# A first LayerNorm spread among the tiles of a weight-preparation loop, in a transformer layer on eight cores

## The chip, the cores and the metric

The kernel runs on all 8 cores of one Trainium2 chip, each with 2 of the 16 sequences and its own copy of the weight preparation. The metric is the device time of the slowest core, in microseconds.

## The reference

One layer: attention with normalised q and k between LayerNorms, then a feed-forward block whose weights are quantised to -1, 0, 1 by the mean of their absolute values. Cut to what matters here:

```python
def _weight_quant(w):
    scale = 1.0 / jnp.clip(jnp.mean(jnp.abs(w)), 1e-05)
    wq = jnp.clip(jnp.round(w * scale), -1.0, 1.0) / scale
    return w + jax.lax.stop_gradient(wq - w)
def _bitlinear(x, w):
    return jnp.einsum('bsi,oi->bso', _act_quant(x), _weight_quant(w))
gate = jax.nn.silu(_bitlinear(x, w_gate))          # w_gate, w_up: 4096 x 1024
up = _bitlinear(x, w_up)
ffn = lambda x: _bitlinear(gate * up, w_down)      # w_down: 1024 x 4096
...
x = x + _layernorm(attn(_layernorm(x)))            # x: 16 x 2048 x 1024
x = x + _layernorm(ffn(_layernorm(x)))
```

## The kernel before

The preparation reads `w_qk` (centred and stored as bf16), then all three feed-forward weights once for their mean absolute values (pass 1), then once more in 96 tiles of 128 x 1024 (pass 2): VectorE quantises a tile, TensorE transposes it in eight 128 x 128 blocks, ScalarE evicts the two halves from PSUM to one of two staging buffers, and GpSimd issues the store to HBM. A staging buffer is written again only when its last store has landed; loads run four slots ahead on the SyncE queue. After pass 2 comes the LayerNorm of the first sequence in 16 tiles of 128 x 1024: load on the same SyncE queue into the buffers that pass 2 used, statistics on VectorE, Ln and Exp on ScalarE, normalise on VectorE, transpose on TensorE, two evictions on ScalarE. A barrier of all engines follows, then the value projection, attention, output projection, the same for the second sequence, and the feed-forward blocks, which read the prepared weights. Each engine runs its instructions in program order, so the order in the text is the order on every engine.

Of the kernel before, what the change touches and what calls it, by code (L numbers as in the profile page):

```python
# [13 lines left out]
ALU = mybir.AluOpType  # L14
# [32 lines left out]
PW0 = 0  # L47
# [44 lines left out]
def build():  # L92
# [188 lines left out]
    for ic in range(8):  # L281
        sl = ic % 2
        w = [("pv", g_rd[ic - 2])] if ic >= 2 else []
        tok = DMA("y", lambda e, ic=ic, sl=sl: e.dma_start(pwf(sl),
                                                           wqk[ic * 128:(ic + 1) * 128, :]), w)
        OP("v", lambda e, sl=sl: e.reduce_sum(
            smal[:, 32:64], pwf(sl).rearrange("p (b j) -> p b j", j=64), AX.X),
           [tok, ("pv", P.n("pv"))], "pv")
        OP("v", lambda e: e.tensor_scalar(smal[:, 32:64], smal[:, 32:64], 1.0 / 64, None,
                                          ALU.mult), [("pv", P.n("pv"))], "pv")  # L290
        vme = P.n("pv")
        wst = [g_st[ic - 2]] if ic >= 2 else []
        for e2 in range(2):
            for half in range(2):
                def fprm(e, sl=sl, e2=e2, half=half):
                    i_ap = pwf(sl).rearrange("p (pp e h j) -> p pp e h j",
                                             e=2, h=2, j=64)[:, :, e2, half, :]
                    o_ap = pwo(sl).rearrange("p (pp h e j) -> p pp h e j",
                                             h=2, e=2, j=64)[:, :, half, e2, :]
                    m_ap = smal[:, 32:64].rearrange("p (pp e h) -> p pp e h",  # L300
                                                    e=2, h=2)[:, :, e2, half]
                    m_ap = m_ap.unsqueeze(2).broadcast_to([128, 8, 64])
                    return e.tensor_tensor(o_ap, i_ap, m_ap, ALU.subtract)
                OP("v", fprm, [("pv", vme)] + wst, "pv")
        g_rd[ic] = P.n("pv")
        g_st[ic] = DMA("g", lambda e, ic=ic, sl=sl: e.dma_start(
            s_wqk[ic * 128:(ic + 1) * 128, :], pwo(sl)), [("pv", P.n("pv"))], queue="g")
    wqk_stoks = dict(g_st)
# [29 lines left out]
    for (name, w_hbm, dstb, nr, ncc) in wmeta:  # L338
        base = pcol[name]
        for idx in range(nr * ncc):  # L340
            rc, cc = divmod(idx, ncc)
            gi_, sl, tok = slot_load(
                w_hbm[rc * 128:(rc + 1) * 128, cc * 1024:(cc + 1) * 1024], "s", "s")
            OP("v", lambda e, sl=sl, co=base + idx: e.reduce_sum(
                smal[:, co:co + 1], w1f(sl), AX.X, apply_absolute_value=True), [tok], "pv")
            cons[gi_] = P.n("pv")
    for (name, w_hbm, dstb, nr, ncc) in wmeta:
        base = pcol[name]
        R, C = w_hbm.shape
# [13 lines left out]
           [("pv", P.n("pv"))], "pv")  # L363
        tokr = DMA("g", lambda e, d=swq[name]: e.dma_start(d[:], rrow[0:1, 0:128]),
                   [("pv", P.n("pv"))], queue="g")
        for e_ in ALL_ENG:
            P.pending.setdefault(e_, []).append(tokr)
        if name in ("wg", "wu"):
# [3 lines left out]
        else:  # L372
# [9 lines left out]
           [("pv", P.n("pv"))], "pv")  # L382
        tokc = DMA("g", lambda e, d=dstc: e.dma_start(d[:], rrow[0:1, 0:128]),
                   [("pv", P.n("pv"))], queue="g")
        for e_ in ALL_ENG:
            P.pending.setdefault(e_, []).append(tokc)
    evacv = {}
    trv = {}
    stok = {}
    p2i = [0]  # L390
    for (name, w_hbm, dstb, nr, ncc) in wmeta:
        for idx in range(nr * ncc):
            rc, cc = divmod(idx, ncc)
            gi_, sl, tok = slot_load(
                w_hbm[rc * 128:(rc + 1) * 128, cc * 1024:(cc + 1) * 1024], "y", "y")
            i2_ = p2i[0]
            p2i[0] += 1
            OP("v", lambda e, sl=sl, n_=name: e.tensor_scalar(
                i16d[0][:], w1f(sl), swq[n_][:], shiftW[:], ALU.mult, ALU.add), [tok], "pv")
            wp2 = [("pv", P.n("pv"))]  # L400
            if (i2_ - 4) in trv:
                wp2.append(("pt", trv[i2_ - 4]))
            OP("v", lambda e, sl=sl: e.tensor_scalar(
                p2o(sl), i16d[0][:], nshiftW[:], -1.0, ALU.add, ALU.max),
               wp2, "pv")
            OP("v", lambda e, sl=sl: e.tensor_scalar(
                p2o(sl), p2o(sl), 1.0, None, ALU.min), [("pv", P.n("pv"))], "pv")
            vq2 = P.n("pv")
            cons[gi_] = vq2
            poff = (i2_ % 2) * 512  # L410
            sl2 = i2_ % 2
            for jb in range(2):
                pb = pT if jb == 0 else pU
                wtr = [("pv", vq2)] if jb == 0 else []
                if jb == 0 and (i2_ - 2) in evacv:
                    wtr.append(("ps", evacv[i2_ - 2]))
                for j in range(4):
                    jj = jb * 4 + j
                    mm(pb[:, poff + j * 128: poff + (j + 1) * 128],
                       p2o(sl)[:, jj * 128:(jj + 1) * 128],  # L420
                       ident[:], True, True, wtr if j == 0 else ())
                ttx = P.n("pt")
                ws_ = [("pt", ttx)]
                if jb == 0 and sl2 in stok:
                    ws_.append(stok[sl2])
                OP("s", lambda e, jb=jb, pb=pb, sl2=sl2, poff=poff: e.activation(
                    ptst(sl2)[:, jb * 512:(jb + 1) * 512], pb[:, poff:poff + 512], AF.Copy),
                   ws_, "ps")
            evacv[i2_] = P.n("ps")
            trv[i2_] = P.n("pt")  # L430

            def fst(e, rc=rc, cc=cc, sl2=sl2, dstb=dstb):
                return e.dma_start(dstb(rc, cc),
                                   ptst(sl2).rearrange("p (a x) -> p a x", x=128))
            stok[sl2] = DMA("g", fst, [("ps", evacv[i2_])], queue="g")
    g_prep_v = P.n("pv")
    g_prep_ps = P.n("ps")
    prep_stoks = [stok[0], stok[1]]
    tap("mbias", lambda: mbias[:, :], [128, 1], F32)
    tap("shiftp", lambda: shiftp[:, :], [128, 1], F32)  # L440
    tap("iswg", lambda: iswg[:, :], [128, 1], F32)
# [2 lines left out]
    for s in range(SEQ):  # L444
        xs = x_in[s * L:(s + 1) * L, :]
        g_a1 = {}
        for tt in range(NT):
            sl = tt % 2
            if tt >= 2:
                w = [("pv", g_a1[tt - 2])]  # L450
            else:
                w = [("pv", g_prep_v)] if s == 0 else []
            tok = DMA("y", lambda e, sl=sl, src=xs[tt * 128:(tt + 1) * 128, :]: e.dma_start(
                wsB[:, sl * 1024:(sl + 1) * 1024], src), w)
            OP("v", lambda e, sl=sl: e.bn_stats(bn6[:, 0:6], wsB[:, sl * 1024:sl * 1024 + 512]),
               [tok], "pv")
            OP("v", lambda e, sl=sl: e.bn_stats(bn6[:, 6:12],
                                                wsB[:, sl * 1024 + 512:(sl + 1) * 1024]),
               [("pv", P.n("pv"))], "pv")
            OP("v", lambda e: e.bn_aggr(mv2[:, 0:2], bn6[:, 0:12]), [("pv", P.n("pv"))], "pv")  # L460
            OP("v", lambda e: e.tensor_scalar(mv2[:, 2:3], mv2[:, 1:2], 1.0, EPS_LN,
                                              ALU.mult, ALU.add), [("pv", P.n("pv"))], "pv")
            rsq(mv2[:, 3:4], mv2[:, 2:3], [("pv", P.n("pv"))])
            sv = P.n("ps")
            OP("v", lambda e, sl=sl: e.tensor_scalar(lnt(sl), wsB[:, sl * 1024:(sl + 1) * 1024],
                                                     mv2[:, 0:1], mv2[:, 3:4],
                                                     ALU.subtract, ALU.mult), [("ps", sv)], "pv")
            vln = P.n("pv")
            for jb in range(2):
                pb = pT if jb == 0 else pU  # L470
                for j in range(4):
                    ic = jb * 4 + j
                    wtr0 = [("pv", vln)]
                    if s == 0 and tt == 0 and jb == 0:
                        wtr0.append(("ps", g_prep_ps))
                    mm(pb[:, j * 128:(j + 1) * 128], lnt(sl)[:, ic * 128:(ic + 1) * 128],
                       ident[:], True, True, wtr0 if ic == 0 else ())
                tv = P.n("pt")
                def fev(e, tt=tt, jb=jb, pb=pb):
                    reg = big[:, LF0 + jb * 8192: LF0 + (jb + 1) * 8192]  # L480
                    dst = reg.rearrange("p (a x) -> p a x", x=2048)[
                        :, :, tt * 128:(tt + 1) * 128]
                    return e.activation(dst, pb[:, 0:512].rearrange("p (a x) -> p a x", x=128),
                                        AF.Copy)
                OP("s", fev, [("pt", tv), ("ps", P.n("ps"))], "ps")
            g_a1[tt] = P.n("pv")
            if tt == 0:
                P.bar(("y",), COMPUTE_SEMS)
                tap("ln1f_t0_s%d" % s, lambda: big[:, LF0:LF0 + 128], [128, 128])
# [386 lines left out]
    for b in range(NB):  # L876
# [26 lines left out]
        for c in range(32):  # L903
# [6 lines left out]
            else:  # L910
                w = [("pt", P.n("pt"))]
                if c == 2:
                    w += prep_stoks
            t1 = DMA("y", lambda e, c=c, slw=slw: e.dma_start(
                wsA[:, slw * 2048: slw * 2048 + 1024], s_wg[c * 128:(c + 1) * 128, :]), w)
            t2 = DMA("y", lambda e, c=c, slw=slw: e.dma_start(
# [285 lines left out]
```

How the kernel before makes its waits and increments, by code:

```python
            def run(eng):  # L1158
                for (fn, waits, incs) in eng_ops[name]:
                    for (sn, val) in waits:
                        eng.wait_ge(sems[sn], val)
                    inst = fn(eng)
                    for (sn, k) in incs:
                        inst.then_inc(sems[sn], k)
                if name == "y":
                    for sn, v in dma_finals:
                        eng.wait_ge(sems[sn], v)
```

## Time and profile before

| | before |
|---|---|
| median of 2 runs | 5723.77 us (5719.96 to 5727.58) |
| profiled execution, its own time | 5725.83 us |
| its span, slowest core (core 3) | 5724.2 us |
| spans of the 8 cores | 5690.5 to 5724.2 us |
| busy share: PE, DVE, ACT, POOL | 61%, 43%, 28%, 8% |
| pass 2, about | 287 to 597 us of the span |
| first LayerNorm, about | 597 to 650 us |

The span runs from the first to the last instruction of the profiled core; the time is the whole execution's. A busy share is an average over stages with different limits, so it doesn't say what bounds a stage. PE is TensorE, DVE is VectorE, ACT is ScalarE, POOL is GpSimd and SP is SyncE; a trailing q marks an engine's queue of issues.

### The profile page before, as it was taken

How to read it: one execution, taken by the hardware profiler on the slowest of the kernel's cores; microseconds unless marked ns; L12 is line 12 of the kernel's file. 1: busy time of each engine (PE TensorE's matmuls, PEld its weight loads, DVE VectorE, ACT ScalarE, POOL GpSimd, SP SyncE). 2: the span in 40 equal slices, each digit the busy share in tenths (PEclk: the TensorE clock that was granted, in tenths of full speed). 3: DMA queues.
4: the chain of work that ended last, by engine and by line, in shares of the span. 5: the costliest groups of instructions: out<-in, count | busy, mean ns of one | idle time of the engine just before them, and what ended most of it. 6: DMA issues, size and time to landing. Idle time of an engine off the chain costs nothing.

```text
span 5724.2 us, 61134 instructions; the slowest of 8 cores (5690.5 to 5724.2 us)
## 1 busy us (share of the span) xinstructions
PE 3500.2 (61%) x14338; PEld 1415.9 (25%) x14338; DVE 2442.0 (43%) x4379; ACT 1614.9 (28%) x3110; POOL 440.5 (8%) x822
## 2 busy tenths in 40 slices
PE   0033357777776455777777548485858585858585
PEld 0022222222221122222222113131313132323231
DVE  6555312122121422221211165666666665666665
ACT  0033325444453022444445202020202020202020
POOL 0012000000002000000000201010101010101010
PEclk9999977777675776776777579797979796979797
DMA  7788300000000520000000145656566656665666
GB/s 227 213 265 245 93 9 7 6 7 6 6 7 3 138 73 5 7 6 6 9 8 3 24 129 173 216 182 219 178 220 177 216 182 206 188 209 190 208 188 209
DMA packets 305689, 667.18 MB, mean 117 GB/s; under 512 B 46280, under 2 KB 62664, under 8 KB 304328
## 3 DMA queue, kind: packets, MB, share of 16 engines
q1 hardware_dynamic: 236840, 469.87, 27.8%
q0 software_dynamic: 54688, 143.07, 7.3%
q10 hardware_dynamic: 13824, 50.34, 2.9%
q8 instruction: 139, 2.28, 0.2%
q14 instruction: 198, 1.62, 0.1%
HBM read 536.87 MB, written 130.02 MB: 117 GB/s over the span
## 4 chain that ended last, share of the span: by engine, by line
PE 28%; DVE 23%; ACT 16%; DMA 15%; issue 15%; DVEq 1%; POOL 1%; SPq 1%; ACTq 1%; POOLq 0%
PE pS L180 16%; PE pU L180 8%; ACT big L644 6%; PE pT L180 4%; DVE wsB L947 3%; DVE ln2f L957 3%; DVE jF L934 3%; ACT ln2f L955 3%; ACT jF L938 3%; DMA wsB<-s_t 3%; DVE jF L1081 2%; DVE i16a L1084 2%; DMA l_all<-rrow 1%; DMA s_wg<-wsA 1%; DMA s_wu<-wsA 1%
## 5 line engine op out<-in xcount | busy, mean ns | idle before, releaser
L180 PE MATMUL pS<-big,wsA 128*128 128x512 bf16 x4096 | 945.9, 385 | 128.1 <-DVE ln2f L957 96.2
L180 PE MATMUL pU<-big 128*65 128x512 bf16 x1280 | 574.2, 499 | 370.9 <-ACT big L644 345.3
L180 PE MATMUL pS<-wsA,big 128*128 128x512 bf16 x2048 | 564.2, 426 | 384.5 <-DVE big L1089 291.3
L180 PEld LDWEIGHTS pS<-big,wsA 128*128 128x128 bf16 x4096 | 388.4, 99 | 683.7 <-issue 275.9
L180 PE MATMUL pS<-wqk,big 128*128 128x256 bf16 x2048 | 397.3, 376 | 136.6 <-DVE qkbuf L608 88.0
L644 ACT ACTIVATE big<-pT,mbias 128x512 bf16<-128x512 f32 x640 | 411.2, 686 | 222.4 <-PE pS L180 123.9
L573 DVE TENSOR_REDUCE statq<-big 128x8 f32<-128x512 bf16 x128 | 87.6, 684 | 888.6 <-ACT big L565 702.5
L644 ACT ACTIVATE big<-pS,mbias 128x512 bf16<-128x512 f32 x640 | 413.0, 693 | 20.4 <-PE pS L180 20.4
L185 ACT ACTIVATE mv<-mv 128x1 f32<-128x1 f32 x128 | 25.9, 202 | 1283.1 <-DVE mv L809 478.9
L180 PEld LDWEIGHTS pS<-wsA,big 128*128 128x128 bf16 x2048 | 196.4, 105 | 737.2 <-issue 608.8
L180 PEld LDWEIGHTS pU<-big 128*65 128x65 bf16 x1280 | 158.0, 123 | 813.7 <-issue 804.6
L180 PE MATMUL pT<-ident,wsA 128*128 128x128 bf16 x384 | 56.2, 300 | 476.9 <-DMA wsB<-wg 276.1
L180 PEld LDWEIGHTS pS<-wqk,big 128*128 128x128 bf16 x2048 | 261.0, 132 | 265.4 <-issue 175.1
L565 ACT ACTIVATE big<-pS 128x256 bf16<-128x256 f32 x256 | 98.3, 384 | 686.8 <-PE pS L180 641.5
L180 PE MATMUL pT<-qkbuf 64*128 64x512 bf16 x640 | 272.1, 480 | 20.1 <-DVE qkbuf L608 20.0
L938 ACT ACTIVATE jF<-jF 128x512 f32<-128x512 f32 x256 | 161.4, 630 | 432.4 <-DVE jF L934 432.3
L608 DVE TENSOR_SCALAR qkbuf<-pS,sQ,bQ 128x256 bf16<-128x256 f32 x128 | 69.6, 544 | 495.8 <-PE pS L180 495.8
L180 PE MATMUL pS<-qkbuf 64*128 64x512 bf16 x640 | 270.8, 477 | 0.0
L957 DVE TENSOR_TENSOR ln2f<-ln2f 128x512 f32<-128x512 f32 x256 | 177.0, 691 | 211.5 <-ACT ln2f L955 211.5
L955 ACT ACTIVATE ln2f<-wsB 128x512 f32<-128x512 f32 x256 | 161.5, 631 | 263.2 <-DVE wsB L947 263.2
L682 POOL DMA_DIRECT2D l_all<-rrow x128 | 62.9, 491 | 2152.8 <-ACT rrow L680 1474.2
L947 DVE TENSOR_TENSOR wsB<-jF 128x512 f32<-128x512 f32 x256 | 177.0, 692 | 105.6 <-ACT jF L938 105.2
(172 smaller groups left out, 3967.1 us busy)
## 6 DMA issues: line engine op xcount, KB each, us to landing
wsA<-s_wd SPq DMA_DIRECT2D x512, 256.0 KB, 5.0
wsA<-s_wg SPq DMA_DIRECT2D x256, 256.0 KB, 3.8
wsA<-s_wu SPq DMA_DIRECT2D x256, 256.0 KB, 4.1
s_t<-wsB POOLq DMA_DIRECT2D x256, 256.0 KB, 2.8
wsB<-s_t SPq DMA_DIRECT2D x256, 256.0 KB, 4.7
wsB<-x_in SPq DMA_DIRECT2D x64, 512.0 KB, 3.8
wsB<-s_x SPq DMA_DIRECT2D x64, 512.0 KB, 4.7
wsB<-wg ACTq DMA_DIRECT2D x32, 512.0 KB, 5.8
```

Of the source, the lines that this page charges most:

```text
L180: e.matmul(o, l, r, start=a, stop=b, tile_position=t_, skip_group_check=True),
L565: OP("s", lambda e, tj=tj, slots=slots: e.activation(junkA[:, tj * 256:(tj + 1) * 256], slots[tj], AF.Square), [("pt", tprj), ("ps", P.n(" ...
L573: OP("v", lambda e: e.reduce_sum(statq[:, 0:8], junkA[:, 0:512].rearrange("p (b j) -> p b j", j=64), AX.X), [("ps", ssq)], "pv")
L608: e.tensor_scalar(buf[:, par * 2048 + ttg * 512 + hf * 256: par * 2048 + ttg * 512 + (hf + 1) * 256], pS[:, cls * 512:cls * 512 + 256], sc ...
L644: OP("s", lambda e, pb=pb, e2=e2, cc=cc: e.activation(pbuf(e2)[:, cc * 512:(cc + 1) * 512], pb[:, cc * 512:(cc + 1) * 512], AF.Exp, bias=m ...
L934: OP("v", lambda e, pb=pb: e.tensor_tensor(jF32[:, 0:512], pb[:, 0:512], crepf[:, 0:512], ALU.mult), wcm, "pv")
L938: OP("s", lambda e: e.activation(jF32[:, 0:512], jF32[:, 0:512], AF.Silu), [("pv", vg1)], "ps")
L947: OP("v", lambda e, slt=slt: e.tensor_tensor(tw(slt), jF32[:, 0:512], jF32[:, 512:1024], ALU.mult), wtw, "pv")
L955: OP("s", lambda e, slt=slt, c=c: e.activation(sqb(c), tw(slt), AF.Square), wsq, "ps")
L957: OP("v", lambda e, c=c: e.tensor_tensor(ln2f[:, 0:512], ln2f[:, 0:512], sqb(c), ALU.max), [("ps", P.n("ps"))], "pv")
L1081: OP("v", lambda e, slt=slt, jh=jh: e.tensor_tensor(jF32[:, jh:jh + 512], tw(slt), crepf[:, 1024:1536], ALU.mult), [tql], "pv")
L1084: OP("v", lambda e, sl2=sl2, jh=jh: e.tensor_scalar(i16d[sl2][:, 0:512], jF32[:, jh:jh + 512], 1.0, shiftp[:], ALU.mult, ALU.add), [("pv", ...
```

## The change

The body of pass 2 becomes a function for each tile, and the functions are called from the LayerNorm loop of the first sequence: LayerNorm tile 0, weight tiles 0 to 5, LayerNorm tile 1, weight tiles 6 to 11, and so on. The LayerNorm's x tiles of the first sequence are loaded into four slots in the part of `big` that `w_qk` was staged in, in place of two slots of `wsB`. The LayerNorm transposes go to `pS` in place of `pT` and `pU`; a weight tile's two halves go both to `pT` or both to `pU`, by the parity of the tile. Each eviction of a weight tile waits for ScalarE's previous instruction to complete. The SyncE barrier after LayerNorm tile 0 is now passed after weight tile 5. The quantisation waits for the scales' transfers by name.

```diff
+        g_wqk_pwf = P.n("pv")
...
-    for (name, w_hbm, dstb, nr, ncc) in wmeta:
-        for idx in range(nr * ncc):
-            rc, cc = divmod(idx, ncc)
-            gi_, sl, tok = slot_load(...)
...
+            def emit_tile(name=name, w_hbm=w_hbm, dstb=dstb, rc=rc, cc=cc):
+                gi_, sl, tok = slot_load(
+                    w_hbm[rc * 128:(rc + 1) * 128, cc * 1024:(cc + 1) * 1024], "y", "y")
...
+                   [tok] + scale_toks[name], "pv")
...
-            poff = (i2_ % 2) * 512
+                pb2 = pT if i2_ % 2 == 0 else pU
...
-                pb = pT if jb == 0 else pU
...
-                ws_ = [("pt", ttx)]
+                    ws_ = [("pt", ttx), ("ps", P.n("ps"))]
                     if jb == 0 and sl2 in stok:
                         ws_.append(stok[sl2])
...
+            pass2_tiles.append(emit_tile)
...
         for tt in range(NT):
-            sl = tt % 2
-            if tt >= 2:
-                w = [("pv", g_a1[tt - 2])]
+            if s == 0:
+                xstg = bigf(PW0 + (tt % 4) * 2048, 1024)
+                if tt >= 4:
+                    w = [("pv", g_a1[tt - 4])]
+                else:
+                    w = [("pv", g_wqk_pwf)]
             else:
-                w = [("pv", g_prep_v)] if s == 0 else []
+                xstg = wsB[:, (tt % 2) * 1024:(tt % 2 + 1) * 1024]
+                w = [("pv", g_a1[tt - 2])] if tt >= 2 else []
...
             for jb in range(2):
-                pb = pT if jb == 0 else pU
...
-                    mm(pb[:, j * 128:(j + 1) * 128], lnt(sl)[:, ic * 128:(ic + 1) * 128],
+                    mm(pS[:, jb * 512 + j * 128: jb * 512 + (j + 1) * 128],
+                       lnt(sl)[:, ic * 128:(ic + 1) * 128],
...
             g_a1[tt] = P.n("pv")
+            if s == 0:
+                for fn in pass2_tiles[6 * tt: 6 * (tt + 1)]:
+                    fn()
             if tt == 0:
                 P.bar(("y",), COMPUTE_SEMS)
```

## Rows read from the trace of the kernel before

**Rows 1.** Windows of core 3: pass 2, then the LayerNorm alone (length; busy us by engine)

```profile
287.00:590.00 303.00, 96.30 (x765) 74.05 (x766) 160.87 (x292) 101.74 (x188) 61.91 (x93) 1.00 0.82 248
...
602.00:648.00 46.00, 11.46 (x92) 8.89 (x93) 30.55 (x61) 17.43 (x46) 0.00 (x0) 1.00 0.45 148
```

**Rows 2.** Timeline within pass 2 (start us, us, engine, line; idle before and releaser)

```profile
441.34 0.60 ACT L426 ACTIVATE wsA<-pT 128x512 bf16<-128x512 f32 x1 [2.40 <-DMA s_wu<-wsA]
...
441.84 0.59 ACT L426 ACTIVATE wsA<-pU 128x512 bf16<-128x512 f32 x1
...
443.02 0.54 POOL L433 DMA_DIRECT2D s_wu<-wsA  x1 [2.95 <-ACT wsA L426]
...
444.39 0.60 ACT L426 ACTIVATE wsA<-pT 128x512 bf16<-128x512 f32 x1 [1.96 <-DMA s_wu<-wsA]
```

**Rows 3.** Chain of waits within pass 2 (start us, us, what)

```profile
443.02 4.10 DMA s_wu<-wsA
```

**Rows 4.** Instruction groups, 585 to 660 us (busy, mean ns; idle before, releasers)

```profile
L465 DVE TENSOR_SCALAR big<-wsB,mv 128x1024 bf16<-128x1024 f32 x16 | 13.0, 812 | 17.4 <-ACT mv L187 17.4
```

More of the change, by code:

```diff
@@ L346, in build @@
             cons[gi_] = P.n("pv")
+    scale_toks = {}
     for (name, w_hbm, dstb, nr, ncc) in wmeta:
@@ L365, in build @@
                    [("pv", P.n("pv"))], queue="g")
+        scale_toks.setdefault(name, []).append(tokr)
         for e_ in ALL_ENG:
@@ L384, in build @@
                    [("pv", P.n("pv"))], queue="g")
+        scale_toks.setdefault(name, []).append(tokc)
         for e_ in ALL_ENG:
@@ L390, in build @@
     p2i = [0]
+    pass2_tiles = []
     for (name, w_hbm, dstb, nr, ncc) in wmeta:
@@ L393, in build @@
             rc, cc = divmod(idx, ncc)
[L394 to L409, printed above, removed]
-            poff = (i2_ % 2) * 512
-            sl2 = i2_ % 2
-            for jb in range(2):
-                pb = pT if jb == 0 else pU
[L414 to L422, printed above, removed]
-                ws_ = [("pt", ttx)]
[L424 to L438, printed above, removed]
+            def emit_tile(name=name, w_hbm=w_hbm, dstb=dstb, rc=rc, cc=cc):
+                gi_, sl, tok = slot_load(
+                    w_hbm[rc * 128:(rc + 1) * 128, cc * 1024:(cc + 1) * 1024], "y", "y")
+                i2_ = p2i[0]
+                p2i[0] += 1
+                OP("v", lambda e, sl=sl, n_=name: e.tensor_scalar(
+                    i16d[0][:], w1f(sl), swq[n_][:], shiftW[:], ALU.mult, ALU.add),
+                   [tok] + scale_toks[name], "pv")
+                wp2 = [("pv", P.n("pv"))]
+                if (i2_ - 4) in trv:
+                    wp2.append(("pt", trv[i2_ - 4]))
+                OP("v", lambda e, sl=sl: e.tensor_scalar(
+                    p2o(sl), i16d[0][:], nshiftW[:], -1.0, ALU.add, ALU.max),
+                   wp2, "pv")
+                OP("v", lambda e, sl=sl: e.tensor_scalar(
+                    p2o(sl), p2o(sl), 1.0, None, ALU.min), [("pv", P.n("pv"))], "pv")
+                vq2 = P.n("pv")
+                cons[gi_] = vq2
+                pb2 = pT if i2_ % 2 == 0 else pU
+                sl2 = i2_ % 2
+                for jb in range(2):
+                    wtr = [("pv", vq2)] if jb == 0 else []
+                    if jb == 0 and (i2_ - 2) in evacv:
+                        wtr.append(("ps", evacv[i2_ - 2]))
+                    for j in range(4):
+                        jj = jb * 4 + j
+                        mm(pb2[:, jb * 512 + j * 128: jb * 512 + (j + 1) * 128],
+                           p2o(sl)[:, jj * 128:(jj + 1) * 128],
+                           ident[:], True, True, wtr if j == 0 else ())
+                    ttx = P.n("pt")
+                    ws_ = [("pt", ttx), ("ps", P.n("ps"))]
+                    if jb == 0 and sl2 in stok:
+                        ws_.append(stok[sl2])
+                    OP("s", lambda e, jb=jb, pb2=pb2, sl2=sl2: e.activation(
+                        ptst(sl2)[:, jb * 512:(jb + 1) * 512], pb2[:, jb * 512:(jb + 1) * 512],
+                        AF.Copy), ws_, "ps")
+                evacv[i2_] = P.n("ps")
+                trv[i2_] = P.n("pt")
+                def fst(e, rc=rc, cc=cc, sl2=sl2, dstb=dstb):
+                    return e.dma_start(dstb(rc, cc),
+                                       ptst(sl2).rearrange("p (a x) -> p a x", x=128))
+                stok[sl2] = DMA("g", fst, [("ps", evacv[i2_])], queue="g")
@@ L447, in build @@
         for tt in range(NT):
-            sl = tt % 2
-            if tt >= 2:
-                w = [("pv", g_a1[tt - 2])]
-            else:
-                w = [("pv", g_prep_v)] if s == 0 else []
-            tok = DMA("y", lambda e, sl=sl, src=xs[tt * 128:(tt + 1) * 128, :]: e.dma_start(
-                wsB[:, sl * 1024:(sl + 1) * 1024], src), w)
-            OP("v", lambda e, sl=sl: e.bn_stats(bn6[:, 0:6], wsB[:, sl * 1024:sl * 1024 + 512]),
+            if s == 0:
[4 more added lines that the diff above has]
+                    w = [("pv", g_wqk_pwf)]
+            else:
+                xstg = wsB[:, (tt % 2) * 1024:(tt % 2 + 1) * 1024]
+                w = [("pv", g_a1[tt - 2])] if tt >= 2 else []
+            tok = DMA("y", lambda e, xstg=xstg, src=xs[tt * 128:(tt + 1) * 128, :]:
+                      e.dma_start(xstg, src), w)
+            OP("v", lambda e, xstg=xstg: e.bn_stats(bn6[:, 0:6], xstg[:, 0:512]),
                [tok], "pv")
-            OP("v", lambda e, sl=sl: e.bn_stats(bn6[:, 6:12],
-                                                wsB[:, sl * 1024 + 512:(sl + 1) * 1024]),
+            OP("v", lambda e, xstg=xstg: e.bn_stats(bn6[:, 6:12], xstg[:, 512:1024]),
                [("pv", P.n("pv"))], "pv")
@@ L464, in build, with fev @@
             sv = P.n("ps")
-            OP("v", lambda e, sl=sl: e.tensor_scalar(lnt(sl), wsB[:, sl * 1024:(sl + 1) * 1024],
-                                                     mv2[:, 0:1], mv2[:, 3:4],
-                                                     ALU.subtract, ALU.mult), [("ps", sv)], "pv")
+            sl = tt % 2
+            OP("v", lambda e, sl=sl, xstg=xstg: e.tensor_scalar(lnt(sl), xstg,
+                                                                mv2[:, 0:1], mv2[:, 3:4],
+                                                                ALU.subtract, ALU.mult),
+               [("ps", sv)], "pv")
             vln = P.n("pv")
             for jb in range(2):
-                pb = pT if jb == 0 else pU
                 for j in range(4):
                     ic = jb * 4 + j
-                    wtr0 = [("pv", vln)]
-                    if s == 0 and tt == 0 and jb == 0:
-                        wtr0.append(("ps", g_prep_ps))
-                    mm(pb[:, j * 128:(j + 1) * 128], lnt(sl)[:, ic * 128:(ic + 1) * 128],
-                       ident[:], True, True, wtr0 if ic == 0 else ())
+                    mm(pS[:, jb * 512 + j * 128: jb * 512 + (j + 1) * 128],
+                       lnt(sl)[:, ic * 128:(ic + 1) * 128],
+                       ident[:], True, True, [("pv", vln)] if ic == 0 else ())
                 tv = P.n("pt")
-                def fev(e, tt=tt, jb=jb, pb=pb):
+                def fev(e, tt=tt, jb=jb):
                     reg = big[:, LF0 + jb * 8192: LF0 + (jb + 1) * 8192]
@@ L482, in fev @@
                         :, :, tt * 128:(tt + 1) * 128]
-                    return e.activation(dst, pb[:, 0:512].rearrange("p (a x) -> p a x", x=128),
-                                        AF.Copy)
+                    return e.activation(dst,
+                                        pS[:, jb * 512:jb * 512 + 512].rearrange(
+                                            "p (a x) -> p a x", x=128), AF.Copy)
                 OP("s", fev, [("pt", tv), ("ps", P.n("ps"))], "ps")
             g_a1[tt] = P.n("pv")
+            if s == 0:
+                for fn in pass2_tiles[6 * tt: 6 * (tt + 1)]:
+                    fn()
             if tt == 0:
@@ L912, in build @@
                 if c == 2:
-                    w += prep_stoks
+                    w += [stok[0], stok[1]]
             t1 = DMA("y", lambda e, c=c, slw=slw: e.dma_start(
```

## The prediction

> Where the change acts, the preparation is bound by neither DVE (160.87 of 303 us) nor ACT (101.74 of 303 us) [rows 1], but by the round trip of the stores of the transposed weights. ACT's first eviction of a tile begins only when the store from two tiles ago has landed; two evictions (1.09 us), 0.6 us until the GpSimd issue, and 4.10 us of store make about 6 us for two tiles, so 3.05 us a tile [rows 2, 3].
>
> The change removes the stretch after it: the first sequence's LayerNorm tiles stood alone for about 46 us, with DMA share 0.45 [rows 1], and are now spread among the 96 weight tiles, one before each six. If they hid entirely, the time would be 5723.8 - 46 = 5678 us. They will not. The normalisation waits for Ln and Exp, which stand on ACT behind the evictions of the tile before; then come the 0.81 us normalise [rows 4] and the next quantisation, about 1.7 us (160.87 / 96) [rows 1], and transposes before ACT can evict again. ACT's ordinary idle is 1.96 to 2.40 us [rows 2], so I estimate that each LayerNorm tile costs 1.5 us on the store chain: 16 x 1.5 = 24 us. The new wait between a tile's two evictions ends their overlap (starts 0.50 us apart, each 0.60 us [rows 2]), perhaps 0.15 us per round trip, 48 x 0.15 = 7 us. The SyncE barrier, now behind six weight tiles, drains the pipeline once: about 8 us, estimated from one store and a load of like length. Sum: -46 + 24 + 7 + 8 = -7 us; as ACT may catch up within a group of six, whose chain is two deep, I put it at -14 us.
>
> The strongest way to the other side: the x loads (about 8.4 MB, at 248 GB/s [rows 1] some 34 us) lengthen stores already running at DMA share 0.82; wholly unhidden on top of the 39 us of costs, that is -46 + 39 + 34, or 5751 us.
>
> I predict 5710 us, range 5682 to 5736 us. Chances: faster by over 2% 0.01, within 2% 0.98, slower by over 2% 0.01, since the whole stretch removed is 0.8% of the time.

## The result and the profile after

The change made the kernel slower.

| | before | changed |
|---|---|---|
| median time | 5727.18 us (5719.29 to 5736.99, 10 runs) | 5755.07 us (5739.76 to 5767.82, 11 runs) |
| ratio of the times, 95% interval | | 1.0048, 1.0035 to 1.0061 |
| profiled execution | 5725.83 us | 5772.22 us |
| spans of the 8 cores | 5690.5 to 5724.2 us | 5708.8 to 5770.6 us |

The ratios here and below are estimated from the single runs, without the few in which one die ran slower at a lower granted clock, so they need not equal the quotient of two medians, which are of all runs.

Every core issues its first weight store, its last one, and then, behind the barrier, the eight loads of `wv`. Means of the eight cores, read from each core's first and last start of those lines:

| mean of 8 cores, us of the span | before | changed |
|---|---|---|
| first weight store | 291.6 | 293.3 |
| last weight store | 590.9 | 670.8 |
| first load of `wv` | 658.5 | 675.5 |
| first store to first `wv` load | 366.9 | 382.2 |
| end of the span | 5710.4 | 5736.7 |

So the stretch behind the last store shrank from 67.6 to 4.7 us, which is 62.9 us gained. The stretch of the 96 weight tiles grew from 299.3 to 377.5 us, which is 78.2 us lost. From the first store to the first load of `wv`, the preparation is 15.3 us longer. The mean span is 26.3 us longer: 1.7 us of that stand ahead of the first store, and 9.2 us behind the first load of `wv`. The last section of the experiments comes back to those.

The marks come from rows such as these. One line of the kernel, core 3 of the kernel before (issue durations in ns, then first and last start in us): the last `s_wd` store and the first load of `wv`.

```profile
L433 POOL DMA_DIRECT2D s_wd<-wsA x32: 885/885/1127, 495.9 to 595.2; - x32
...
L499 POOL DMA_DIRECT2D big<-wv x16: 535/574/605, 663.0 to 2067.6; - x16
```

The same two lines of the changed kernel, core 3: the wait between them is nearly gone, but both come later.

```profile
L440 POOL DMA_DIRECT2D s_wd<-wsA x32: 885/885/1188, 557.4 to 680.8; - x32
...
L510 POOL DMA_DIRECT2D big<-wv x16: 532/566/599, 685.4 to 2092.9; - x16
```

A window of the changed kernel, core 3, 303 us of the mixed loop; the columns are those of [rows 1].

```profile
301.00:604.00 303.00, 88.34 (x700) 67.39 (x697) 155.33 (x288) 106.53 (x197) 48.58 (x75) 1.00 0.68 220
```

Against [rows 1], the DMA share fell from 0.82 to 0.68 and the rate from 248 to 220 GB/s, though there are now more bytes to move and more work to overlap. VectorE and TensorE are less busy; only ScalarE works a little more, 106.5 us for 101.7. The stretch is longer because everybody waits more. The timeline of the changed kernel, core 5, over two thirds of one group of six tiles, shows at what:

```profile
443.02 1.29 ACT L433 ACTIVATE wsA<-pU 128x512 bf16<-128x512 f32 x2
443.47 0.54 POOL L440 DMA_DIRECT2D s_wu<-wsA  x1 [4.48 <-ACT wsA L433]
444.20 0.20 ACT L185 ACTIVATE mv<-mv 128x1 f32<-128x1 f32 x1
444.49 0.20 ACT L187 ACTIVATE mv<-mv 128x1 f32<-128x1 f32 x1
444.80 0.81 DVE L474 TENSOR_SCALAR big<-big,mv 128x1024 bf16<-128x1024 f32 x1 [8.33 <-ACT mv L187]
...
445.53 0.81 DVE L405 TENSOR_SCALAR i16a<-wsB,swuq,shiftW 128x1024 int16<-128x1024 f32 x1
445.73 0.78 PEld L180 LDWEIGHTS pS<-ident,big 128*128 128x128 bf16 x8 [7.30 <-issue]
...
446.50 1.29 ACT L490 ACTIVATE big<-pS 128x512 bf16<-128x512 f32 x2 [1.80 <-PE pS L180]
...
447.67 2.25 SPq L334 DMA_DIRECT2D wsB<-wu  x2
...
448.58 1.29 ACT L433 ACTIVATE wsA<-pT 128x512 bf16<-128x512 f32 x2 [0.79 <-PE pT L180]
...
450.46 0.54 POOL L440 DMA_DIRECT2D s_wu<-wsA  x1 [4.73 <-ACT wsA L433]
...
451.50 6.53 SPq L334 DMA_DIRECT2D wsB<-wu  x4
...
457.61 1.29 ACT L433 ACTIVATE wsA<-pT 128x512 bf16<-128x512 f32 x2 [5.83 <-DMA s_wu<-wsA]
```

The evictions from 443.02 are those of the last weight tile before the LayerNorm tile. Ln and Exp start only behind them, at 444.20. VectorE had run ahead, finished its statistics and idled 8.33 us for the Exp. When it normalises at 444.80, nothing is left in the engines behind it: TensorE idled 7.30 us, and the next weight eviction starts at 448.58. No weight load was issued while VectorE stood, as no slot came free; from 447.67 on, six follow, and the next x load among them. The group row that answers [rows 4] is this one of the changed kernel, core 3 (busy, mean ns, idle before): 128.3 us of idle for 15 normalises, where it was 17.4 us for 16.

```profile
L474 DVE TENSOR_SCALAR big<-big,mv 128x1024 bf16<-128x1024 f32 x15 | 12.2, 812 | 128.3 <-ACT mv L187 128.3
```

The chain of waits of the same stretch (start us, us, what), core 5 of the changed kernel:

```profile
443.75 0.45 issue
444.20 0.20 ACT mv L185
444.49 0.21 ACT mv L187
...
444.80 0.82 DVE big L474
...
445.76 0.71 PE pS L180 x5
446.50 0.61 ACT big L490
447.19 0.61 ACT big L490
447.80 0.59 PE pT L180 x4
448.58 0.61 ACT wsA L433
449.27 0.61 ACT wsA L433
449.98 0.48 issue
450.46 7.06 DMA s_wu<-wsA
457.61 0.61 ACT wsA L433
```

Before, this chain was only stores, evictions and issues, as here on core 3 of the kernel before:

```profile
436.49 4.77 DMA s_wu<-wsA
...
441.84 0.60 ACT wsA L426
...
443.02 4.10 DMA s_wu<-wsA
...
447.70 0.60 ACT wsA L426
...
448.88 4.87 DMA s_wu<-wsA
```

Now some 4.4 us of Ln, Exp, normalise, transposes and LayerNorm evictions stand in it, from 444.20 to 448.58, and the store issued next, beside the burst of loads, took 7.06 us, where the three above took 4.10 to 4.87. The next group's Ln started at 467.68, so the group took 23.5 us; before, 299.3 / 96 x 6 = 18.7 us. Not every store became longer: the median of a core's 96 stores, from issue to landing, is 4.4 to 4.7 us before and 3.6 to 4.5 us now, but the longest store of a core took 6.4 to 7.3 us before and takes 8.8 to 11.7 us now. The Trainium skill, DMA: Bandwidth & Descriptors, section "Issuing engines are not separate DMA queues", says that transfers issued by different engines run on the same 16 DMA engines and interleave; the long stores beside the SyncE loads agree with it.

### The profile page after: what moved, and what is told of

Same layout as the page of the kernel before. It is cut to its first block, busy times and chain, and to the rows that moved or that the text cites. A ratio compares the mean times of both kernels' runs of the same rounds, so it can differ in the third digit from the quotient of the medians.

```text
span 5770.6 us, 61300 instructions; the slowest of 8 cores (5708.8 to 5770.6 us)
## 1 busy us (share of the span) xinstructions
PE 3505.7 (61%) x14121; PEld 1426.7 (25%) x14338; DVE 2444.2 (42%) x4379; ACT 1623.6 (28%) x3110; POOL 444.0 (8%) x822
## 4 chain that ended last, share of the span: by engine, by line
PE 31%; DVE 22%; ACT 16%; issue 14%; DMA 14%; DVEq 1%; POOL 1%; ACTq 1%; SPq 1%; POOLq 0%
PE pS L180 19%; PE pU L180 8%; ACT big L655 6%; PE pT L180 4%; DVE wsB L958 3%; DVE ln2f L968 3%; DVE jF L945 3%; ACT ln2f L966 2%; ACT jF L949 2%; DMA wsB<-s_t 2%; DVE jF L1092 2%; DVE i16a L1095 2%; DMA l_all<-rrow 2%; DMA s_wd<-wsA 1%; DMA s_wu<-wsA 1%
## 5 line engine op out<-in xcount | busy, mean ns | idle before, releaser
L180 PE MATMUL pS<-big,wsA 128*128 128x512 bf16 x4013 | 962.3, 393 | 124.3 <-DVE ln2f L968 86.8
L180 PE MATMUL pS<-ident,big 128*128 128x128 bf16 x768 | 100.7, 286 | 530.5 <-DMA wsB<-wg 282.8
L693 POOL DMA_DIRECT2D l_all<-rrow x128 | 62.9, 491 | 2155.2 <-ACT rrow L691 1479.5
```

The costliest lines, as they stand in the source:

```text
L180: e.matmul(o, l, r, start=a, stop=b, tile_position=t_, skip_group_check=True),
```

## Experiments

The four of this first part ran on one chip, where the kernel before took 5716.79 us (31 runs); the changed kernel itself was not run there. "Store to `wv`" is the mean of eight cores from the first weight store to the first `wv` load: 366.9 us before, 382.2 us changed.

| | median | ratio to before, 95% interval | store to `wv` | weight tiles |
|---|---|---|---|---|
| Ln and Exp three tiles earlier | 5714.99 us | 1.0005, 0.9987 to 1.0022 | 348.4 us | 343.6 us |
| wait between evictions taken out | 5732.01 us | 1.0029, 1.0012 to 1.0046 | 367.6 us | 362.9 us |
| order undone alone | 5728.14 us | 1.0018, 0.9999 to 1.0038 | 366.9 us | 301.2 us |
| 12 of 16 x loads left out | 5728.81 us | 1.0013, 0.9997 to 1.0028 | 357.7 us | 352.9 us |

### Ln and Exp three tiles earlier

`ln_stats` holds the x load, both `bn_stats`, `bn_aggr`, Ln and Exp of a tile.

```diff
+        def ln_stats(tt):
...
-                for fn in pass2_tiles[6 * tt: 6 * (tt + 1)]:
+                for fi, fn in enumerate(pass2_tiles[6 * tt: 6 * (tt + 1)]):
                     fn()
+                    if fi == 2 and tt + 1 < NT:
+                        ln_stats(tt + 1)
```

> Only the order is changed: the x load, statistics, Ln and Exp of the next LayerNorm tile stand behind the third weight tile of each group of six; normalise, transposes and evictions stay where they are. Theory A (head-of-line: VectorE, which runs up to three tiles ahead, sits about 8.3 to 8.7 us per LayerNorm tile waiting for an Exp that stands on ScalarE behind evictions; meanwhile no load slot comes free, and the burst of loads that follows stretches the next store to about 7 us): VectorE's idle before the normalise falls under 2 us, a group of six tiles takes about 20 us in place of 23.4, preparation ends some 45 us earlier, 5755 falls to about 5708 us. Theory B (the added traffic of x lengthens the stores): the same bytes, so within 10 us of 5755. Theory C (the wait between a tile's two evictions and the SyncE barrier): within 10 us of 5755.

The time came to 5714.99 us, a ratio of 1.0005, and the preparation was 33.8 us shorter than the changed kernel's. Both are outside what theories B and C allow. Theory A missed inside, though: the preparation shrank by 33.8 us and not by 45, and VectorE's idle before the normalise did not fall under 2 us but stayed at about 7 us, as the waits of core 1 of this kernel show, 300 to 640 us (total, times, longest):

```profile
DVE big L482 <- ACT mv L187: 89.3, 13, 9.5
```

What changed is what stands behind VectorE meanwhile. Timeline of this kernel, core 1:

```profile
443.36 1.29 ACT L433 ACTIVATE wsA<-pT 128x512 bf16<-128x512 f32 x2 [2.81 <-DMA s_wu<-wsA]
444.54 0.19 ACT L185 ACTIVATE mv<-mv 128x1 f32<-128x1 f32 x1
444.75 0.78 PEld L180 LDWEIGHTS pT<-ident,wsA 128*128 128x128 bf16 x8 [3.32 <-issue]
...
444.82 0.20 ACT L187 ACTIVATE mv<-mv 128x1 f32<-128x1 f32 x1
445.13 0.81 DVE L482 TENSOR_SCALAR big<-big,mv 128x1024 bf16<-128x1024 f32 x1 [3.96 <-ACT mv L187]
...
448.24 1.29 ACT L433 ACTIVATE wsA<-pU 128x512 bf16<-128x512 f32 x2 [3.21 <-DMA s_wu<-wsA]
...
449.67 1.29 ACT L433 ACTIVATE wsA<-pT 128x512 bf16<-128x512 f32 x2
```

TensorE already transposes weights at 444.75, while VectorE still waits, and the eviction at 448.24 is held by a store and by nothing else, as before the change. So it is not VectorE's idle that costs, but that everything behind it runs dry. The run moved the x load and the statistics together with Ln and Exp, so their shares are not told apart; that VectorE still waited for the Exp speaks for the order on ScalarE. Windows of the same 280 us, core 1, first this kernel:

```profile
300.00:580.00 280.00, 86.69 (x704) 69.20 (x704) 162.89 (x298) 107.01 (x198) 52.50 (x75) 1.00 0.77 250
```

and the changed kernel of the last experiment below:

```profile
300.00:580.00 280.00, 80.05 (x634) 61.33 (x635) 141.26 (x262) 99.85 (x186) 43.65 (x70) 1.00 0.64 219
```

The rate is back at 250 GB/s from 219. Over the eight cores it is 239 to 252 GB/s here and 219 to 227 GB/s there.

### The wait between a tile's evictions taken out

```diff
-                    ws_ = [("pt", ttx), ("ps", P.n("ps"))]
+                    ws_ = [("pt", ttx)]
```

> Only the wait of each weight tile's eviction on ScalarE's own previous instruction is taken out. Before, the two evictions started 0.50 us apart, with the wait 0.69 us. Theory C (this wait is a main cost): a group of six comes back from 23.4 towards 19 us, the time to about 5730. Theory A: 0.19 us on two or three round trips per group of six, 16 groups, so 6 to 9 us, about 5748 us. Theory B: no difference.

The preparation shrank by 14.6 us. Timeline of this kernel, core 1: two evictions take 1.08 us together, where they took 1.29 us.

```profile
433.16 1.08 ACT L433 ACTIVATE wsA<-pT 128x512 bf16<-128x512 f32 x2 [5.88 <-DMA s_wu<-wsA]
```

That is 0.9 us a group, and in sum about twice the 6 to 9 us that theory A expected. 0.21 us for each of some four or five tiles a group would give that; which tiles of a group pay it wasn't counted. Not a main cause, but no trifle.

### The order undone alone

```diff
         g_a1 = {}
+        if s == 0:
+            for fn in pass2_tiles:
+                fn()
         for tt in range(NT):
...
-            if s == 0:
-                for fn in pass2_tiles[6 * tt: 6 * (tt + 1)]:
-                    fn()
```

> Everything of the change is kept except the interleaving: all 96 weight tiles are emitted first, then the 16 LayerNorm tiles (four x slots, pS, the wait between evictions, the parity of the tile's PSUM tensor all stay). Theory A: the time is that of the kernel before plus 48 x 0.19 = 9 us for the wait between evictions, minus some 4 us for x tiles loaded ahead: about 5732 us. Theory B: x traffic no longer meets the stores, so about the same 5732. Theory C: the costs of the wait stay, so 5745 to 5755 us.

The preparation took 366.9 us, exactly the kernel before's, with the weight tiles at 301.2 us for 299.3: the wait between evictions costs about 2 us here, where ScalarE waits for the store anyway. All of the 15.3 us comes with the order, and theory C falls. The time is another matter. The ratio, 1.0018 with an interval that touches 1, is not told from the expected 1.001, but the mean span of the eight cores, over all runs, was 5708.1 us in the 10 runs of this kernel and 5698.0 us in the 31 runs of the kernel before. So about 10 us came with the change's other edits, and the preparation from the first store on doesn't hold them.

### Twelve x loads left out

```diff
+            if s == 0 and tt >= 4:
+                wld = [("pv", P.n("pv"))]
+            else:
+                tok = DMA("y", ...)
+                wld = [tok]
```

> Of the first sequence's 16 x loads the last 12 are left out, and the LayerNorm works on what the four slots hold: the computation lacks the x of tiles 4 to 15 there. Everything else is as in the changed kernel. Theory B (x traffic, 0.5 MB per group beside 4.5 MB of loads and stores, stretches the stores): the group of six falls from 23.4 to about 20 us and the time to about 5715 us. Theory A: the VectorE stall of 8 us and the burst of weight loads stay; at most 0.5 MB at 248 GB/s = 2 us per group could go, I expect 0.5 us, so 5745 to 5755 us. Theory C: about 5755 us.

Without these loads the LayerNorm of tiles 4 to 15 works on old x, so only the time of this kernel can be read. The preparation shrank by 24.5 us, between theory A's 8 and theory B's 40 or more. So theory B holds in part. Windows of this kernel, core 1:

```profile
300.00:580.00 280.00, 87.58 (x694) 67.19 (x695) 157.10 (x288) 107.83 (x200) 48.59 (x74) 1.00 0.65 219
```

The rate is the changed kernel's, 219 GB/s (217 to 219 over the eight cores). With 6.3 MB less (12 x 0.524 MB) a loop that runs at 219 GB/s ends 29 us earlier; 24.5 us was measured. So most of the time of the x bytes had not been hidden. The longest store of a core is back at 7.0 to 7.7 us, so the x loads had a part in the longest stores.

### Both kernels once more, on one chip

The profile of before was a single one, and in it the stages after the preparation, 5710.4 - 658.5 = 5051.9 us, were shorter than in the five other profiles, by 6 to 24 us (and not 8 to 17, as the first expectation below has it). Both kernels were therefore run again, unaltered, on one chip.

> The changed kernel once more, unaltered, on the chip of its partner in this call. The four experiments so far place 15 us of its loss between the first weight store and the value projection's weight loads (382.2 us against 366.9, means of the eight cores), yet the time rose by 28 us, and each of the four also took 8 to 17 us more after the preparation than the one profile of the kernel before. Theory A (the order on ScalarE is the whole cause, the rest is scatter of a single profile): preparation 382 us again, the second attention stretch and the rest as in the repeated profile of before, within 4 us. Theory D (something of the change costs time in the later stages as well): 8 to 15 us longer there. Either way a ratio between 1.003 and 1.006.

> The kernel before once more, unaltered, for a second profile on the same chip and as a check of what a ratio of 1.000 looks like. Theory A: its second attention stretch, 1195.7 us in the first profile against 1202.7 to 1208.9 in the four experiments, comes out near 1203 here, so that the first profile was merely short, and the ratio lies within 0.001 of 1. Theory D: again near 1196 us, and the stages after the preparation 5052 us in sum, 8 to 15 us under those of the changed kernel.

The changed kernel took 5752.6 us, ratio 1.0048 (1.0014 to 1.0082), the kernel before against itself 1.0013 (0.9977 to 1.0049).

| mean of 8 cores, us | before | changed |
|---|---|---|
| first weight store | 287.2 | 294.3 |
| first load of `wv` | 650.8 | 673.4 |
| first store to first `wv` load | 363.5 | 379.1 |
| `wv` load to the end of the span | 5051.9 | 5053.5 |
| span | 5702.7 | 5726.9 |

Windows of the kernel before, core 1, for comparison with the three above:

```profile
300.00:580.00 280.00, 90.98 (x720) 69.62 (x720) 145.24 (x266) 98.76 (x183) 60.72 (x91) 1.00 0.81 249
```

Of the 24.2 us between the spans, 22.6 us are there at the first `wv` load, and 1.6 us come after it. So for the sum theory D doesn't show in this pair. But theory A's other half, that the first profile of before was merely short, missed: the later stages took 5051.9 us again, and the second attention stretch (last load of `wv` to last load of `wout`, mean of eight cores) 1197.1 us, not 1203. With the first profile's 1195.7 us that makes two profiles of the kernel before under 1198 us, where all six profiles of kernels with the change have 1202.7 to 1208.9 us, the one with the order undone 1202.7. So 5.6 us or more of this stretch go with the change and not with the interleaving, as theory D had it. In this pair the part behind it was 3 us shorter, in the first pair 4 us longer; what of the change reaches so far was not tried.

## Why the prediction was wrong

**The main cause.** The kernel became 28 us slower (5755.07 us for 5727.18) because the change makes the preparation longer, not shorter: with both kernels profiled on one chip, the first load of `wv` comes 22.6 us later, of 24.2 us in the mean span. From the first weight store to that load it takes 15.6 us more (15.3 in the first pair of profiles). With the weight tiles and the LayerNorm tiles put back one after the other, and every other edit kept, that stretch took 366.9 us, as in the kernel before. So it is the interleaving that makes the preparation longer. The first weight store comes later too, by 1.7 us in the first pair and 7.1 us in the second; the first LayerNorm tile now stands ahead of it. Behind the preparation the first pair differs by 9.2 us more, the pair on one chip by 1.6 us; that part stays open, see below.

**The prediction placed the bound rightly.** It said that the weight tiles go at the pace of the store's round trip, not at VectorE's or ScalarE's. The trace after shows VectorE no busier, 155 us in 303 where it was 161, and the weight stretch 78 us longer all the same.

**The gain was undersized.** It took 46 us for the stretch that goes away. From the last weight store to the first `wv` load it was 67.6 us, and 4.7 us are left, so 62.9 us were gained: ramp, barrier and the last stores belong to it too.

**The step that failed is the cost of a LayerNorm tile to the store chain.** The prediction put it at 1.5 us, 24 us in all, and its whole cost at 39 us, of which it took some back because ScalarE might catch up within a group. The weight stretch grew by 78.2 us, 4.9 us for each LayerNorm tile. Three runs take it apart:

- *The order on ScalarE.* Ln and Exp stood behind the evictions of the last tile of a group, so VectorE, which had run ahead, waited about 8 us for them, and by then TensorE and ScalarE had worked off all they had; the next weight eviction came only after normalise, quantise and transposes, and the group of six tiles took 23.5 us where it had taken 18.7. With the x load, statistics, Ln and Exp moved together behind the third tile of the group, the weight stretch took 343.6 us, 33.9 us less. VectorE's wait shrank only from 8.3 to 6.9 us (means on one core), but three weight tiles were still on their way through TensorE and ScalarE, and the loop's DMA rate rose from 219 to 250 GB/s on the core compared, the level of the kernel before. The prediction named this order, and took ScalarE's usual idle off it as if the stages behind stayed filled. The Trainium skill, TensorE: Matmul & The Clock Gate, section "Architectural detail: the array is 16× 32×32, not 1× 128×128", calls the queues of ScalarE and VectorE strict FIFO; the trace agrees, with Ln and Exp following the last eviction at once (444.20 us behind one begun at 443.02).
- *The bytes of x.* The prediction counted them at zero in its sum, and priced them at 34 us only in its way to the other side. With 12 of the 16 loads left out the weight stretch was 24.6 us shorter; scaled to 16 that is an estimate of 33 us. On the core compared the loop moved 219 GB/s with them and without them.
- *The wait between a tile's two evictions.* Counted at 7 us; taken out alone it gave back 14.6 us in the interleaved loop. With the order undone and this wait kept, the weight stretch was only 2 us longer than in the kernel before.

The prediction's fourth term, 8 us for the SyncE barrier, was not isolated; the trace has VectorE wait once, 11.7 us, for the x load behind it. 33.9, 33 and 14.6 us make 81 us, the size of the 78.2 us that the stretch grew, though they overlap and need not add up.

**The way to the other side was the true one.** x loads wholly unhidden on top of all costs, 5751 us; 5755 us was measured. The number is near partly by luck, as both the gain and the cost of the order were larger than it had them, and up to 9 us of the loss lie behind the preparation, where it had nothing.

**What stays open.** Something of the change other than the interleaving costs time behind the preparation. With the order undone and the other edits kept, the mean span of the eight cores was 5708.1 us (10 runs) against 5698.0 us for the kernel before (31 runs on the same chip), though the preparation took the same 366.9 us from its first store on, and its profile has that store no later (285.5 us against 287.2 and 291.6 us). Part of it is the second attention stretch: 1195.7 and 1197.1 us in the two profiles of the kernel before, 1202.7 to 1208.9 us in all six profiles of kernels with the change. Which edit does it, and how, no run isolates.

With Ln and Exp moved up, the same shows more strongly. The preparation is 18.5 us shorter than that of the kernel before (348.4 against 366.9 us), but the time is equal (ratio 1.0005, 0.9987 to 1.0022), and the mean span over all runs only 3.2 us shorter (5694.8 against 5698.0 us). Its profile has 5075.7 us from the first `wv` load to the end of the span, for 5051.9 us, but it is of the slowest of the ten runs, with a mean span 24 us above that of the other nine, and exaggerates the loss. Its runs show the mean granted clock of a core under 0.79 in 47 of 80 cases, the kernel before in 21 of 248 on the same chip. That goes with cores that fall to 0.50 in the preparation, five in this profile; their later stages took 5076.4 us, those of the other three 5074.7 us. So no tie between this clock and the later stages shows.

## What to carry to other kernels

Work woven into a pipelined loop must not put a short round trip between two engines behind the loop's own backlog: issue its first half early enough that the stages behind still hold tiles while the leading engine waits. Before weaving transfers into a loop, divide the sum of the bytes by the rate that the loop reaches (here 83.9 MB at 249 GB/s is 337 us, where the two stages stood at 367 us in a row): unless the loop's rate rises, that alone limits the gain to about 30 us, an estimate, and a DMA share under 1 is no free room when the loop is held by its own round trips. A wait that costs almost nothing in one loop (2 us) can cost several times that (15 us) in another order of the same work.

## What the runs showed of the hardware

In five of the eight profiles, of both orders, one or more cores had TensorE's granted clock at 0.50, the 1.2 GHz level, through most or all of the weight stretch, where the others had 1.00, 2.4 GHz. The slices of core 2 of the changed kernel:

```profile
PE   0022367777776445777777548585858585858585
...
PEclk9955577777776767777776579777979797969798
```

Windows of the same core: a stretch ahead of the first transposes, which begin at 299.6 us, and the moment at which the clock fell. Behind the length of a window stand the busy us and instructions of PE, PEld, DVE, ACT and POOL, then the granted clock, the DMA share and GB/s.

```profile
130.00:200.00 70.00, 0.00 (x0) 0.00 (x0) 45.87 (x39) 0.00 (x0) 0.00 (x0) 1.00 0.96 279
...
303.00:306.00 3.00, 1.21 (x16) 0.92 (x16) 2.62 (x5) 1.19 (x2) 1.51 (x2) 1.00 0.76 253
306.00:310.00 4.00, 1.22 (x11) 1.01 (x12) 2.55 (x5) 2.39 (x4) 0.54 (x1) 0.50 0.22 85
```

So the recorded clock was 1.00 while TensorE had nothing to do, and fell to 0.50 after the first bursts of transposes. The Trainium skill, TensorE: Matmul & The Clock Gate, section "What's actually happening", has the low level as the default that activity releases; the rows of this core, with 1.00 ahead of the first transposes and 0.50 behind them, do not bear that out, and cores with the same program differ. With the order undone, core 2 had 0.50 in the weight stretch too, though its TensorE waited at most 5.9 us at a time there, where the changed kernel's stood idle for 7 us and more. No cost of it shows here: on core 2 of the changed kernel, at 0.50, the transposes into `pT` took 311 ns in the median, on core 0, at 1.00, also 311 ns, and core 6, at 0.50 too, ended its preparation (672.7 us) before the mean of the eight (675.5 us).
